# In the chain stage: h rounded behind t and turned ahead of the down product, the next tile's first gate and up part behind it, ScalarE's scalings moved

### What does this kernel compute?

```python
def _fp8(x):
    return x.astype(jnp.float8_e4m3fn).astype(jnp.float32)

def _reorder_quantize_x(x, idx):
    scale = jnp.max(jnp.abs(x)) / GLOBAL_DIV
    xr = (x / scale)[:, idx]
    scale_x = jnp.max(jnp.abs(xr), axis=1, keepdims=True) / FP8_MAX
    qx = _fp8(xr / scale_x)
    return (qx, scale_x, scale)

def _qlinear(qx, scale_x, scale, W, idx, out_idx=None):
    Wr = W[:, idx]
    w_scale = jnp.max(jnp.abs(Wr), axis=1, keepdims=True) / FP8_MAX
    qw = _fp8(Wr / w_scale)
    y = qx * scale_x @ (qw * w_scale).T * scale
    ...
# layer 2: H = 512, I = 1408
# h quantized -> gate and up products -> t = silu(gate) * up, quantized -> down product -> y
# layer 3: router softmax over 64 experts, top 8, at most 64 tokens of a sequence group per expert
```

### What was edited?

VectorE takes the range of h (step s) between the range and the rounding of t (step s - 1), and rounds h right behind t, ahead of the placing of tile s - 2. ScalarE spreads h right behind t. TensorE turns the rounded h ahead of the down product, and the gate and up part 0 of tile s follows the down product, ahead of the turn of y; it was the first product of the next step. Part 1 gets a wait for the positions of an earlier tile. Of ScalarE's 24 scalings of a step, the four that lay ahead of the first gate and two of six behind the exponents are gone from there; the shares are now 4, 2, 12 and 6.

```diff
--- before.py
+++ after.py
@@ -844,9 +844,9 @@
     LINKS = 8
     PARTS = 3
     ALL = (0, PARTS * K)
-    SHARES = tuple(zip((0, 4, 8, 10, 18), (4, 8, 10, 18, PARTS * K)))
+    SHARES = tuple(zip((0, 4, 6, 18), (4, 6, 18, PARTS * K)))
     PAIR = 2 * STEPS
-    KEPT, CHOSEN, PLACED = 1, 5, 17
+    KEPT, CHOSEN, POSITIONS, PLACED = 1, 5, 12, 17
     with Stage(nc, name) as s:
         two = lambda n, shape, d=FP32: [s.sb(f"{n}{j}", shape, d) for j in range(2)]
         space = lambda k: hT[:, k * PAIR * 16:(k + 1) * PAIR * 16]
@@ -996,6 +996,8 @@
             def gate_up(i, b):
                 pe.wait_ge(qh_kept, i + 1)
                 after(pe, t_done, NB * i + b - 1)
+                if b == 1:
+                    after(pe, route_step, PLACED * (i - 2) + POSITIONS)
                 if b == 2:
                     after(pe, route_step, PLACED * (i - 1) + KEPT)
                 for half, ps in enumerate((ps_g, ps_u)):
@@ -1059,7 +1061,6 @@
                 if real(step):
                     turn_total(step)
                 if real(step - 1):
-                    gate_up(step - 1, 0)
                     gate_up(step - 1, 1)
                 if real(step - 2):
                     logits(step - 2)
@@ -1076,9 +1077,12 @@
                 if real(step - 1):
                     turn_t(step - 1, 0)
                     turn_t(step - 1, 1)
+                if real(step):
+                    turn_qh(step)
+                if real(step - 1):
                     down(step - 1)
                 if real(step):
-                    turn_qh(step)
+                    gate_up(step, 0)
                 if real(step - 1):
                     turn_y(step - 1)
 
@@ -1156,13 +1160,11 @@
                 ahead = step + 2
                 if real(step):
                     sigmoid_in(step)
-                if real(ahead):
-                    scale_idents(ahead, SHARES[0])
                 if real(step - 1):
                     gate(step - 1, 0)
                     gate(step - 1, 1)
                 if real(ahead):
-                    scale_idents(ahead, SHARES[1])
+                    scale_idents(ahead, SHARES[0])
                 if real(step - 2):
                     keep_rows(step - 2)
                 if real(step - 1):
@@ -1173,21 +1175,22 @@
                 if real(step - 2):
                     exponents(step - 2)
                 if real(ahead):
-                    scale_idents(ahead, SHARES[2])
+                    scale_idents(ahead, SHARES[1])
                 if real(step - 1):
                     spread(step - 1, t_round, t, spread_t, tinv20, t_spread)
+                if real(step):
+                    spread(step, h_round, hs, spread_h, hinv20, h_spread)
                 if real(ahead):
-                    scale_idents(ahead, SHARES[3])
+                    scale_idents(ahead, SHARES[2])
                 if real(step + 1):
                     keep_total(step + 1)
                 if real(step - 1):
                     keep_qt(step - 1, 0)
                     keep_qt(step - 1, 1)
                 if real(step):
-                    spread(step, h_round, hs, spread_h, hinv20, h_spread)
                     keep_qh(step)
                 if real(ahead):
-                    scale_idents(ahead, SHARES[4])
+                    scale_idents(ahead, SHARES[3])
                 if real(step - 1):
                     sigmoid_out(step - 1)
 
@@ -1324,15 +1327,16 @@
                     gated(i, 3)
                     dve.wait_ge(t_done, NB * (i + 1))
                     range_of(i, t_round, t, tmax, tscale[i % 2], tinv, tinv20)
+                if real(step):
+                    dve.wait_ge(h_kept, step + 1)
+                    range_of(step, h_round, hs, hmax, hscale[step % 2], hinv, hinv20)
                 if real(step - 1):
                     i = step - 1
                     rounded(i, t_round, t_spread, t, spread_t, moved_t, tinv, qt, qt_turned, 2 * i)
+                if real(step):
+                    rounded(step, h_round, h_spread, hs, spread_h, moved_h, hinv, qh, qh_turned, step)
                 if real(step - 2):
                     place(step - 2)
-                if real(step):
-                    dve.wait_ge(h_kept, step + 1)
-                    range_of(step, h_round, hs, hmax, hscale[step % 2], hinv, hinv20)
-                    rounded(step, h_round, h_spread, hs, spread_h, moved_h, hinv, qh, qh_turned, step)
                 if real(step - 1):
                     scale_y(step - 1)
                     add_y(step - 1)
```

### What did one profiled run look like?

One profiled execution on the slowest core, in us unless ns is written; L12 is line 12 of the kernel. 1 busy time (PEld: TensorE's weight loads), 2 busy tenths in 40 slices (PEclk: granted clock), 3 DMA queues, 4 the chain that ended last, 5 costly groups with the idle time before them and its releaser, 6 DMA issues. The chain is left out here.

```text
span 3593.9 us, 45421 instructions
## 1 busy us (share of the span) xinstructions
PE 2072.3 (58%) x8743; PEld 1085.6 (30%) x8744; DVE 2136.3 (59%) x3260; ACT 1212.8 (34%) x2500; POOL 1700.8 (47%) x1874
## 2 busy tenths in 40 slices
PE   0000003139999999991311138888666666649997
PEld 0000002125555555550211024444323333323332
DVE  5676885228888888875577445555546666621121
ACT  0002000024444444430101037777656566421111
POOL 0003552455555555546227726666646666422332
PEclk9999999559999999995655569999878888769998
DMA  8976677553434444216743346556363322139997
GB/s 209 207 167 133 148 152 253 211 193 122 145 116 147 143 155 138 84 71 169 262 175 122 110 142 220 185 174 199 107 173 110 85 57 54 31 86 246 259 263 193
DMA packets 229978, 558.59 MB, mean 155 GB/s; under 512 B 75261, under 2 KB 100478, under 8 KB 222596
## 3 DMA queue, kind: packets, MB, share of 16 engines
q1 hardware_dynamic: 144868, 317.70, 28.3%
q0 software_dynamic: 60976, 187.20, 18.3%
q10 hardware_dynamic: 24048, 52.70, 6.1%
HBM read 636.95 MB, written 289.52 MB: 258 GB/s over the span
## 5 line engine op out<-in xcount | busy, mean ns | idle before, releaser
L1547 PE MATMUL tiles_ps_g<-tiles_wgu,tiles_xgT 128*128 (+1 forms) x2056 | 623.8, 440 | 26.5 <-ACT tiles_xgT L1594 10.4
L1566 PE MATMUL tiles_ps_y<-tiles_wd,tiles_midT 128*128 (+2 forms) x1222 | 513.2, 537 | 0.3
L1954 POOL TENSOR_TENSOR all_hT<-all_hT 128x512 f32<-128x512 f32 x192 | 327.8, 1717 | 76.8 <-DVE all_hT L1890 69.2
L1547 PEld LDWEIGHTS tiles_ps_g<-tiles_wgu,tiles_xgT 128*128 128x128 f32 (+2 forms) x2056 | 284.1, 145 | 225.8 <-issue 105.8
L1515 POOL DMA_DIRECT2D l_y_rows<-tiles_y x289 | 164.3, 568 | 316.0 <-DVE tiles_y L1669 295.4
L751 POOL DMA_INDIRECT l_x_rows<-send_rows,send_picked x208 | 213.2, 1025 | 139.5 <-DVE send_picked L719 76.4
L1547 PE MATMUL tiles_ps_u<-tiles_wgu,tiles_xgT 128*128 x776 | 266.3, 486 | 0.0
L1610 ACT ACTIVATE tiles_sil<-tiles_ps_g 128x384 f32<-128x384 f32 (+1 forms) x161 | 68.4, 425 | 489.8 <-PE tiles_ps_u L1547 313.9
L518 PE MATMUL route_ps_lgT<-all_hT,route_gw 128*16 (+3 forms) x64 | 36.9, 732 | 319.6 <-DMA route_gw<-in_l_router 319.6
L1566 PEld LDWEIGHTS tiles_ps_y<-tiles_wd,tiles_midT 128*128 128x128 f32 (+2 forms) x1222 | 170.4, 151 | 160.7 <-issue 132.1
L1500 POOL DMA_INDIRECT out_rows<-tiles_y,tiles_ids x64 | 91.2, 1425 | 259.8 <-DMA out_rows<-tiles_y,tiles_ids 220.1
(11 more groups left out here) (316 smaller groups left out, 4889.8 us busy)
## 6 DMA issues: line engine op xcount, KB each, us to landing
tiles_wgu<-l_gate_up SPq DMA_DIRECT2D x97, 1536.0 KB
tiles_wd<-l_down SPq DMA_DIRECT2D x97, 768.0 KB
tiles_wgu<-l_gate_up_bf SPq DMA_DIRECT2D x192, 384.0 KB
l_x_rows<-route_zeros SPq DMA_DIRECT2D x24, 2048.0 KB, 29.7
tiles_wgu<-in_l_gate_up SPq DMA_DIRECT2D x64, 768.0 KB
tiles_wd<-l_down_bf SPq DMA_DIRECT2D x192, 192.0 KB
l_gate_up<-unpack_gate_up_out ACTq DMA_DIRECT2D x68, 384.0 KB
tiles_xg<-l_x_rows SPq DMA_DIRECT2D x97, 256.0 KB, 2.7
```

The lines of the kernel that those rows point to most:

```text
L1547: last = pe.matmul(ps[b][:, 0:hi - lo], xgT[t.j][:, kt, :], home(wgu, at, kt)[:, lo:hi], start=kt == 0, stop=kt == CT - 1)
L1566: last = pe.matmul(ps_y[t.j % 2][:, :], midT[t.j][:, c, :], home(wd, at, c), start=c == 0, stop=c == IC - 1)
L1954: add = lambda a, b: pool.tensor_tensor(a, a, b, ALU.add).then_inc(self.sums, 1)
```

### What were the times without the change?

| | |
|---|---|
| time, median of 3 runs | 3585.35 us (3582.88 to 3590.75) |
| the profiled execution's own time | 3595.46 us |
| its span in the trace | 3593.9 us |
| granted clock of PE, mean | 0.859 |
| busy in the span | PE 2072.3 us (58%), DVE 2136.3 (59%), ACT 1212.8 (34%), POOL 1700.8 (47%) |
| first and last matmul of a down product | 2663.7 and 3172.8 us |

### What did the forecast say?

The prediction took a ring of hand-overs, with no engine full, to bound the chain. 14 steps with a send at 0.2 us and two without at 1.7 gave about 6 us: 3579 us, range 3562 to 3588.

### Faster or slower?

The kernel now needs 0.57% more time.

| | before | changed |
|---|---|---|
| time, median of 5 runs | 3587.71 us | 3610.5 us (3603.0 to 3612.41) |
| ratio to before | | 1.0057 (95% interval 1.0038 to 1.0076) |
| span of the profiled execution | 3593.9 us | 3610.8 us |
| granted clock of PE, mean | 0.859 | 0.847 |
| a step of the chain, from one scaling of y to the next, mean of 15 | 33.66 us | 35.49 us |

The change costs about 20 us (0.57%). The chain stage lost more than the spans of the two profiled executions show: 15 steps of 1.83 us more are 27 us, against 17 us between the spans. In them the first turn of a total in the chain came at 2610.6 us in the changed kernel and at 2618.5 before, so the stages ahead of it, which the change does not touch, happened to hide 8 us of that.

The account below looks back on a forecast made before the run.

Parts of the forecast that it names:

- the ring of hand-overs: In the chain: no engine is full; a 34.0 us step runs from POOL's first SiLU scaling to the next tile's gate.
- the seam: Around POOL's first SiLU part: ACT is late; the part starts 0.1 to 0.3 us earlier, or 1.7 by ACT alone.
- its smaller terms: On TensorE: turning h delays the down product about 0.5 us; gate and up part 0 holds up y's turn some 0.5.
- The rival named: Part 0 behind the down product at low clock; with later sends could add 0.5 us a step, 3593 us; slower 0.14.
- POOL's sends: Ahead of POOL's SiLU part: rounding h first (2.4 us) makes sends end later, leaving 0.1 to 0.3 us gain.
- the moved scalings: On ScalarE: six scalings are over during the down product's 4.88 us; four (1.26 us) go behind the first gates.

### Why was the prediction wrong?

The change turns a rounded h ahead of the down product, runs the next tile's first gate and up part behind it, and moves ScalarE's scalings. The forecast was 3579 us, slightly faster, with 3562 to 3588; the kernel took 3610.5, 1.0057 of before.

**The main cause.** With the new order on TensorE and VectorE, TensorE's granted clock falls from 1.00 to 0.50 (2.4 to 1.2 GHz) in parts 2 and 3 of gate and up, the turn of h and the head of the combination, and parts 2 and 3 and the turn of h lie on the ring of hand-overs that sets the step. Four products of 352 columns went from 0.76 to 1.33 us and the turn of h from 0.66 to 1.11. The mean step of the chain went from 33.66 to 35.49 us, 27 us over 15 steps. Twelve products a step that nobody reads, put where TensorE had idled, held the clock at 1.00 in parts 2 and 3 of all but one of the last 15 tiles (it had been low in 14) and took the changed kernel from 3610.5 to 3575.9 us (1.0057 to 0.9985 of before), while the kernel before with the same products took 3577.2 (0.999), no clear gain. Behind the seam, the stretch from one rounding of t to the next SiLU part on POOL, a step of the changed kernel took 18.61 us in the mean and 16.31 with the products, against 16.50 before. In a kernel with only part 0 back in its old place the steps fell into two kinds with the same order of instructions: 32.4 to 33.8 us at a mean clock of 0.84 to 0.85, 36.3 to 37.5 us at 0.76 to 0.77; in four of them an add on VectorE that started together with POOL's SiLU part, 2.3 us in place of 0.68, is part of the difference. The Trainium skill, "TensorE: Matmul & The Clock Gate", Part 1, says that "the default state is throttled, and activity releases the throttle"; the extra products bear that out in this case, since more work made the engine's other work faster.

**The step that failed.** The forecast summed only the seam, from the rounding of t to the SiLU part on POOL, and put the stretch behind it at nothing: it took parts 2 and 3 and all up to the next rounding of t at their old durations, with no reason given. The seam came out as forecast: 17.52 us in place of 17.77 in the step at about 2900 us, 17.29 in place of 17.51 in the mean of 12 tiles, against a forecast gain of 0.1 to 0.3, and its smaller terms came near: the down product started 0.42 us later behind the rounding of t, and the turn of y 0.35 later behind its scaling, where the forecast had about 0.5 for each. In the same step the stretch behind it went from 16.25 to 18.07 us: 0.26 by part 2 and 1.15 by part 3 (products at the low clock), and 0.42 in the rounding of t, whose spread on ScalarE came 0.29 later behind the range (the turn of h took 0.45 longer, and ScalarE's copy, table load and spread follow it); the other 0.13 is VectorE's first pass over t, 1.03 us in place of 0.89, with no cause shown. In the mean of 12 tiles the stretch went from 16.50 to 18.61. The same products took longer because the granted clock had fallen, and it fell elsewhere than before because the change had altered what TensorE did ahead of them.

**The rival named, and its size.** The forecast named the low clock, but in one place only: part 0 right behind the down product, 0.5 us a step, 3593 us. Its first half took 0.97 us and its second 0.76, so that place cost little. The fall that cost came 10 us later, at parts 2 and 3, where the forecast had not looked; the step became 1.8 us longer.

**The step that held: POOL's sends.** The forecast said that rounding h ahead of the placing makes the eight sends start and end later, so that ScalarE's earlier SiLU part finds POOL busy. In the changed kernel POOL goes from the last send straight to the SiLU part, which ScalarE had done some 1.4 us earlier. With seven sends in place of eight, on top of the extra products, the kernel took 3559.7 us in place of 3575.9, 1.16 us for each of 14 steps.

**The step that was not split.** The forecast counted the moved scalings together with the rest. With the scalings moved and nothing else the kernel took 3570.6 us, 0.994 of before, with steps of 31.9 to 33.0 us; the change without them took 3618.4 us, 1.0074. What gains is that ScalarE's four scalings (1.26 us) no longer stand ahead of the first gate: POOL's wait ahead of the SiLU part went from 2.73 to 1.39 us in one step of that kernel. They stand behind the spread of t now, and not behind the gates as the forecast says, where there are four as before. Beside the new order of TensorE and VectorE that gain is all but gone: the seam took 16.02 us with the scalings alone and 17.29 in the whole change, since the sends, held up by the rounding of h, end later than ScalarE's part. So against the scalings alone the new order costs twice: about 1.3 us a step through the sends, and about 2 us through the clock.

**What stays open.** With part 0 put back the kernel took 1.0053 of before: part 3 was at the low clock in 4 tiles of 15 in place of 14, but parts 0 and 1 were in 4 others. So the place of part 0 has a share in where the clock falls, and the time did not come back with it. What is left, rounding h behind t and turning it ahead of the down product, was not tried apart. Nor did the runs show what in TensorE's work or idle time makes the clock fall: the kernel before has the same fall in two of its first 12 steps (35.7 us at 0.77), and its other steps escape it with idle stretches that are only a few tenths shorter (1.74 against 1.96 us ahead of part 2).

### What carries over to other kernels?

Where an engine's clock follows its activity, price a reordering over the whole ring and not only where the diff acts: list the products on the critical path with the granted clock that each now has, and ask what they would cost at the other one. A diff of several moves is worth timing in parts: here a move of one engine's side work gave 0.6%, and the larger move beside it took that and as much again; and the gains of the parts need not add up, as another engine can come to hold the same step. Before an engine's work is made ready earlier, look at what its reader does just then; work that was moved ahead of another engine's trigger (the rounding ahead of the placing and the sends) can be what holds the reader.

### What did the runs show of the hardware?

Twelve unread products of 128x512 a step, in groups of four that take 1.03 us each in the trace, made the changed kernel faster, from 3610.5 to 3575.9 us (from 1.0057 to 0.9985 of before). The granted clock fell at different places of successive steps of one loop with the same instructions in the same order: with part 0 put back it was 0.50 at part 3 of one step and 1.00 at that of the next. It fell although TensorE was never idle for long: in the kernel before, from the first down product to 3120 us, no idle stretch of TensorE is over 1.92 us, and the clock falls to 0.50 some 26 times, about twice a step. A send of POOL, an indirect DMA of 128 rows, keeps POOL for 1.0 us with 0.3 us to the next, and one send less a step brought 1.16 us a step. With part 0 put back an add on VectorE that started 0.04 to 0.12 us behind POOL's SiLU parts took 2.27 to 2.33 us in four steps, and 0.68 in the others; in each of the four it ended 0.56 us behind POOL's parts.
